# Packed expert table and a later placing in a three-layer mixture-of-experts kernel on one Trainium2 core

## The chip, the cores and the metric

The kernel runs on one core of a Trainium2 chip. The metric is device time in microseconds (us) of one execution.

The engines are named as in the profile: PE is TensorE (PEld its weight loads, PEq or PEldq the instructions that its sequencer handles alone, such as register work and waits), DVE is VectorE, ACT is ScalarE, POOL is GpSimd, SP is SyncE. L1562 is line 1562 of the kernel before.

## The reference

Input `x` is 4 sequences of 512 tokens with 256 values. Three layers follow each other: a feed-forward block, an attention block and the feed-forward block again, each added to `x`. The change touches only the expert part of the feed-forward block:

```python
def _L0_ffn_ref(hidden_states, ...):            # E = 16 experts, K = 6 of them per token, I = 176, SI = 352
    ...
    x = x + ao                                  # causal softmax attention, 16 heads
    h = rmsnorm(x, ln2_w)
    t = h.reshape(-1, d)
    probs = jax.nn.softmax(t @ gate_w.T, axis=-1)
    topv, topi = jax.lax.top_k(probs, K)
    topv = topv / jnp.sum(topv, axis=-1, keepdims=True)
    cw = jnp.zeros((T, E), t.dtype).at[jnp.arange(T)[:, None], topi].add(topv)
    g = jnp.einsum('td,eid->eti', t, eg_w)
    u = jnp.einsum('td,eid->eti', t, eu_w)
    routed = jnp.einsum('eti,edi,te->td', jax.nn.silu(g) * u, ed_w, cw)
    shared = jax.nn.silu(t @ sg_w.T) * (t @ su_w.T) @ sd_w.T
    return x + (routed + shared).reshape(b, s, d)
...
x = x + 0.5 * _L0_ffn_ref(_layernorm(x), ...)
x = x + _L0_attn_ref(_layernorm(x), ...)
x = x + 0.5 * _L0_ffn_ref(_layernorm(x), ...)
```

## The kernel before, in words

The 2048 tokens are 16 tiles of 128. A layer of the feed-forward kind is a norm phase, an attention phase and the expert phase `moe_phase`; the expert phase has the tag f1m in the first layer and f2m in the third. Barriers stand between phases. Every engine has a program of its own, written out in order, and semaphores join them.

An expert phase has these stages.

1. Norm, gate logits, softmax, the six largest of 16 per token, and each token's rank within its experts. A token takes part in six experts, so it has six slots. The slots of an expert are padded to whole tiles of 128; `SLOT_TILES` = 111 tiles are always worked.
2. The shared experts, one token tile at a time (`shared_up`, `shared_turn`, `shared_down` on PE, `shared_silu` and `shared_hi` on ACT, `shared_part` on DVE), 16 iterations. Woven into iterations 8 to 15 is the placing of the tokens. For each token tile and each of its six slots, DVE makes a one-hot of the place within the slot tile (`hot_a`, 128 wide, by compare), POOL makes the difference of the slot tile's number to 0..110 (`hot_e`, 111 wide, f32, L1434), ACT turns it into its absolute value and then into `relu(id - id * |difference|)`, which is the token's number where the difference is 0 and 0 elsewhere (`name_tokens`, `hot_b`, L1679 and L1684), and PE multiplies `hot_a` by `hot_b` into one bank, which collects the token number of every slot (`place_tokens`, L1531). Each buffer has `HOT` = 4 copies. DVE turns the bank into `rows` (`slot_rows`, L1896), the row indices for the gathers.
3. `turn_table` and `tile_rows` give a table by slot tile: `expert1` (expert number plus 1), `w_slot` (which of the `W_SLOTS` = 10 places in SBUF holds the expert's weights) and `y_tile` (where the result goes).
4. The tile loop, 111 iterations. POOL gathers the 128 token rows of a slot tile (`gather`, L1411). PE does in iteration i: `turn_h(i-2)` (two transposes, L1562), `turn_z(i+1)` (two transposes, L1540), `up(i)` (six matmuls of 352 columns), `down(i-3)` (five of 256 columns). `turn_h(i)` waits for the semaphore `gated` of tile i, which DVE's `gate_up(i)` raises; `up(i)` waits for DVE's `z_low(i)` and for the weights. ACT copies the rounded parts, makes the silu, and issues the store of a finished tile (`store_out`, L1664). SP fetches the weights of the experts in order and raises `w_ready` by 1 per expert.
5. The returns. For each k of 6, POOL waits (L1452) until the tiles of expert 10 + k are stored, and then gathers 16 tiles of rows back (`bring_back`, L1421). DVE adds the 96 gathered tiles to `x` with the tokens' factors (`add_back`, L1980), all of them after its work of the tile loop. The ring of gather buffers has 72 places.

Where the change reads the table, at the head of each iteration on PE:

```python
e1 = pe.value_load(expert1[0:1, i:i + 1], min_val=1, max_val=EXPERTS)
where[i] = pe.value_load(w_slot[0:1, 0, i:i + 1], min_val=0, max_val=W_SLOTS - 1)
```

Of the kernel before, what the change touches and what calls it, by code (L numbers as in the profile page):

```python
# [24 lines left out]
P = 128  # L25
# [23 lines left out]
W_SLOTS = 10  # L49
# [1152 lines left out]
def moe_phase(nc, tag, y, x, consts, drams, out_dram):  # L1202
# [4 lines left out]
    with ExitStack() as ctx:  # L1207
# [30 lines left out]
        expert1 = sb("expert1", [1, SLOT_TILES], I32)  # L1238
        y_tile = sb("y_tile", [1, SLOT_TILES], I32)
        tile_end = sb("tile_end", [1, EXPERTS], I32)  # L1240
        w_slot = sb("w_slot", [1, 2, SLOT_TILES], I32)
        w_slot_f = sb("w_slot_f", [1, 2, SLOT_TILES])
# [51 lines left out]
        which_tile = over("which_tile", [P, TILES, TOPK])  # L1294
        hot_a = over("hot_a", [P, HOT, TOPK, P], F16)
        hot_e = over("hot_e", [P, HOT, TOPK, SLOT_TILES])
# [29 lines left out]
        e_ready, e_abs = sem("e_ready"), sem("e_abs")  # L1326
# [30 lines left out]
        def _(sp):  # L1357
# [3 lines left out]
            def confirm(e):  # L1361
                sp.wait_ge(w_in[e % 4], 16 * (e // 4 + 1))
                sp.sem_inc(w_ready, 1)
# [17 lines left out]
            sp.wait_ge(experts_ready, 5)  # L1381
# [15 lines left out]
        def _(pool):  # L1397
# [31 lines left out]
            pool.wait_ge(loaded, 64)  # L1429
            pool.wait_ge(where_ready, 2)  # L1430
            for t in range(TILES):
                if t >= HOT:
                    pool.wait_ge(b_ready, t - HOT + 1)
                pool.tensor_tensor(hot_e[:, t % HOT, :, :], iota_tile.unsqueeze(1).to_broadcast([P, TOPK, SLOT_TILES]),  # L1434
                                   which_tile[:, t, :].unsqueeze(2).to_broadcast([P, TOPK, SLOT_TILES]),
                                   ALU.subtract).then_inc(e_ready, 1)
# [10 lines left out]
            pool.wait_ge(experts_ready, 5)  # L1447
# [10 lines left out]
        def _(pe):  # L1458
# [84 lines left out]
            def up(i, e1, slot):  # L1543
                pe.wait_ge(w_ready, e1)
                pe.wait_ge(x_split, i + 1)
                if i >= 2:
                    pe.wait_ge(gated, i - 1)
                e = bass.ds(slot, 1)
                for k in range(KT):
                    at = slice(P * k, P * k + P)  # L1550
                    cols = slice(2 * INNER * k, 2 * INNER * k + 2 * INNER)
                    low = slice(EXPERT_HI + 2 * INNER * k, EXPERT_HI + 2 * INNER * k + 2 * INNER)
                    last = product(pe, bank[:, R_U[i % 2], 0:2 * INNER], zT_hi[:, i % 2, at], zT_lo[:, i % 2, at],
                                   ws[:, e, cols], ws[:, e, low], k == 0, k == KT - 1)
                last.then_inc(up_done, 1)
# [58 lines left out]
            where = {}  # L1614
            turn_z(0)
            for i in range(SLOT_TILES + 3):
                if i < SLOT_TILES:
                    e1 = pe.value_load(expert1[0:1, i:i + 1], min_val=1, max_val=EXPERTS)
                    where[i] = pe.value_load(w_slot[0:1, 0, i:i + 1], min_val=0, max_val=W_SLOTS - 1)
                if 0 <= i - 2 < SLOT_TILES:  # L1620
                    turn_h(i - 2)
                if i + 1 < SLOT_TILES:
                    turn_z(i + 1)
                if i < SLOT_TILES:
                    up(i, e1, where[i])
                if i >= 3:
                    down(i - 3, where.pop(i - 3))

        @block.scalar
        def _(act):  # L1630
# [83 lines left out]
            act.wait_ge(experts_ready, 5)  # L1714
# [17 lines left out]
        def _(dve):  # L1732
# [127 lines left out]
            def hot(t):  # L1860
                if t >= HOT:
# [3 lines left out]
                                  ALU.is_equal).then_inc(a_ready, 1)  # L1865

# [12 lines left out]
            def tile_rows():  # L1879
                dve.wait_ge(table_turned, 1)  # L1880
                dve.tensor_scalar(expert1[:, :], table_ps[:, 0, 0:SLOT_TILES], float(EXPERTS - 1), 1.0, ALU.min,
                                  ALU.add).then_inc(experts_ready, 1)
# [7 lines left out]
                dve.tensor_tensor(w_slot[:, 0, :], w_slot_f[:, 0, :], w_slot_f[:, 1, :], ALU.add).then_inc(experts_ready, 1)  # L1890
# [8 lines left out]
            def y_shifts():  # L1899
                dve.wait_ge(experts_ready, 5)  # L1900
# [297 lines left out]
```

## Time and profile before

| | us |
|---|---|
| median of 3 runs | 3333.77 |
| lowest, highest | 3333.26, 3341.24 |
| the profiled execution | 3336.94 |
| its span in the profile | 3335.4 |

The profile is one execution. Busy time counts compute instructions only; what a sequencer does alone stands in rows with a "q" behind the engine's name and is not counted as busy. A releaser in brackets is inferred from semaphore events: it is the event that came last before the instruction, and need not be the one it waited for. The granted clock is given in shares of PE's full speed. The phase f1m begins near 756 us of the span and f2m near 2835 us.

### The profile page before, as it was taken

Reading aid. Unit: us, or ns where it says so; the run is one execution under the profiler, and the core shown is the slowest. Engines: PE = TensorE matmul, PEld = TensorE weight load, DVE = VectorE, ACT = ScalarE, POOL = GpSimd, SP = SyncE. Lnnn points to the kernel's source line nnn. Section 1 sums busy time; section 2 is a strip of 40 time slices with the busy share of each in tenths; the row PEclk is TensorE's granted clock in tenths of the full one; section 3 lists DMA queues with packets and bytes.
Section 4 is the critical chain, followed back from the end, with each engine's and each line's share of the span. In section 5 each row is a group of like instructions: output and inputs, shape, how many; then the busy total and the mean of one; then the engine's idle time right before and its main releaser. Section 6 shows DMA issues by size and latency. Waiting matters only on the chain. (4 is left out here: it accounts for less than half of the span.)

```text
span 3335.4 us, 60575 instructions
## 1 busy us (share of the span) xinstructions
PE 2854.0 (86%) x17738; PEld 2505.9 (75%) x17800; DVE 2097.9 (63%) x5092; ACT 1673.4 (50%) x4311; POOL 1613.2 (48%) x1890
## 2 busy tenths in 40 slices
PE   5999999987677717999999998699999998767771
PEld 4888888876677716888888887588888887667771
DVE  6555555556455567887888886655555554745555
ACT  4555555544433305676666765555555554433330
POOL 2535344443570676676676765223232322357067
PEclk9999999999999968999999999799999999889995
DMA  3424243112561421000000000100000000256143
GB/s 131 160 80 149 94 142 101 56 64 97 187 219 58 142 77 36 1 20 8 17 11 7 14 1 1 39 1 14 14 14 14 13 1 2 96 192 218 55 139 101
DMA packets 149678, 232.39 MB, mean 70 GB/s; under 512 B 17586, under 2 KB 123699, under 8 KB 142963
## 3 DMA queue, kind: packets, MB, share of 16 engines
q1 hardware_dynamic: 91936, 113.57, 10.1%
q0 software_dynamic: 25312, 85.55, 8.3%
q10 hardware_dynamic: 32114, 29.24, 2.6%
q8 instruction: 175, 2.87, 0.4%
q14 instruction: 141, 1.15, 0.1%
HBM read 134.20 MB, written 94.11 MB: 68 GB/s over the span
## 5 line engine op out<-in xcount | busy, mean ns | idle before, releaser
L575 POOL TENSOR_TENSOR f2at_e<-f2at_e,f2at_rden 128x512 f32<-128x512 f32 (+3 forms) x256 | 176.3, 720 | 477.1 <-DVE f2at_rden L1019 477.1
L575 POOL TENSOR_TENSOR f1at_e<-f1at_e,f1at_rden 128x512 f32<-128x512 f32 (+3 forms) x256 | 176.3, 718 | 369.1 <-DVE f1at_rden L1019 361.0
L575 POOL TENSOR_TENSOR aa_e<-aa_e,aa_rden 128x512 f32<-128x512 f32 (+3 forms) x256 | 214.1, 864 | 138.4 <-DVE aa_rden L1026 138.4
L848 ACT ACTIVATE f1at_e<-f1at_s_ps,f1at_nmax 128x512 f32<-128x512 f32 (+3 forms) x256 | 132.7, 525 | 126.4 <-DVE f1at_nmax L993 126.4
L848 ACT ACTIVATE f2at_e<-f2at_s_ps,f2at_nmax 128x512 f32<-128x512 f32 (+3 forms) x256 | 132.7, 525 | 126.2 <-DVE f2at_nmax L993 126.2
L993 DVE TENSOR_REDUCE f1at_nmax<-f1at_s_ps 128x1 f32<-128x512 f32 (+3 forms) x256 | 113.2, 483 | 101.3 <-PE f1at_s_ps L701 101.3
L993 DVE TENSOR_REDUCE f2at_nmax<-f2at_s_ps 128x1 f32<-128x512 f32 (+3 forms) x256 | 113.1, 483 | 100.0 <-PE f2at_s_ps L701 99.9
L1010 DVE CUSTOM_DVE_ANT_0 aa_e<-aa_s_ps,block_mask 128x384 f32<-128x384 f32 (+3 forms) x256 | 120.5, 490 | 72.4 <-PE aa_s_ps L86 64.6
L1036 DVE TENSOR_TENSOR f2at_pt_lo<-f2at_t_ps,f2at_pt_hi 128x384 fp32r<-128x384 f32 (+1 forms) x192 | 103.7, 595 | 96.3 <-ACT f2at_pt_hi L866 96.3
L1036 DVE TENSOR_TENSOR f1at_pt_lo<-f1at_t_ps,f1at_pt_hi 128x384 fp32r<-128x384 f32 (+1 forms) x192 | 103.6, 595 | 96.2 <-ACT f1at_pt_hi L866 96.2
L972 DVE SCALAR_TENSOR_TENSOR aa_relu_z<-aa_exp_z,aa_relu_z 128x512 f32<-128x512 f32 x128 | 155.1, 1212 | 6.2 <-ACT aa_relu_z L837 6.2
L585 POOL TENSOR_TENSOR aa_loc<-aa_loc,aa_rden 128x512 f32<-128x512 f32 x64 | 93.0, 1453 | 73.0 <-DVE aa_rden L1030 73.0
L873 ACT ACTIVATE f2at_ao_hi<-f2at_pv_ps 128x512 fp32r<-128x512 f32 x64 | 38.3, 598 | 168.7 <-PE f2at_proj_ps L86 106.6
L873 ACT ACTIVATE f1at_ao_hi<-f1at_pv_ps 128x512 fp32r<-128x512 f32 x64 | 38.3, 598 | 167.8 <-PE f1at_proj_ps L86 106.6
L1985 DVE TENSOR_TENSOR f1m_hT_lo<-f1m_bank,f1m_hT_hi 128x256 fp32r<-128x256 f32 x111 | 47.1, 424 | 108.3 <-ACT f1m_hT_hi L1659 108.3
L1421 POOL DMA_INDIRECT f2m_zg<-yrows,f2m_y_row x80 | 103.0, 1287 | 25.4 <-issue 19.8
L1985 DVE TENSOR_TENSOR f2m_hT_lo<-f2m_bank,f2m_hT_hi 128x256 fp32r<-128x256 f32 x111 | 47.1, 424 | 108.0 <-ACT f2m_hT_hi L1659 107.0
L1421 POOL DMA_INDIRECT f1m_zg<-yrows,f1m_y_row x80 | 100.6, 1257 | 26.9 <-issue 19.5
L84 PE MATMUL f1at_proj_ps<-f_hT_hi,f1at_wqk_hi 128*128 128x512 f32 x256 | 112.2, 438 | 0.0
L84 PE MATMUL f2at_proj_ps<-f_hT_hi,f2at_wqk_hi 128*128 128x512 f32 x256 | 112.0, 438 | 0.0
L591 POOL TENSOR_TENSOR aa_e<-aa_e,aa_loc 128x128 f32<-128x128 f32 x256 | 109.4, 459 | 5.0
L826 ACT ACTIVATE aa_qk<-aa_proj_ps 128x512 f32<-128x512 f32 x128 | 76.4, 602 | 64.6 <-PE aa_proj_ps L86 64.6
(538 smaller groups left out, 11690.5 us busy)
## 6 DMA issues: line engine op xcount, KB each, us to landing
yrows<-f1at_zero SPq DMA_DIRECT2D x21, 1792.0 KB, 8.9
wsplit<-f1at_split_cut POOLq DMA_DIRECT2D x16, 1088.0 KB
f1m_ws<-wsplit SPq DMA_DIRECT2D x16, 1088.0 KB, 7.4
f2m_ws<-wsplit SPq DMA_DIRECT2D x16, 1088.0 KB, 7.4
yrows<-f1m_yo ACTq DMA_DIRECT2D x111, 128.0 KB
yrows<-f2m_yo ACTq DMA_DIRECT2D x111, 128.0 KB
f1at_split_raw<-wraw_in POOLq DMA_DIRECT2D x18, 608.0 KB, 6.3
wshared<-f1at_split_cut POOLq DMA_DIRECT2D x2, 1088.0 KB
```

The source lines that it names most:

```text
L84: pe.matmul(out, a_hi, b_hi, start=first, stop=False, skip_group_check=shared_bank)
L575: last = pool.tensor_tensor(w, w, rden[:, n % 2, int(linear), i:i + 1].to_broadcast([P, WIDTH[i]]), ALU.mult)
L585: pool.tensor_tensor(loc[:, n % 2, :, :], loc[:, n % 2, :, :], rden[:, n % 2, 0, :].unsqueeze(2).to_broadcast([P, TPS, P]), ALU.mult).then ...
L591: last = pool.tensor_tensor(w, w, loc[:, n % 2, i, :], ALU.add)
L848: last = act.activation(e[:, buf, E_AT[i]:E_AT[i] + WIDTH[i]], s_ps[:, (SU * n + unit) % S_BANKS, start:start + WIDTH[i]], ACT.Exp, bias=n ...
L873: act.activation(ao_hi[:, n % GROUP, :], pv_ps[:, 0, :], ACT.Copy).then_inc(ao_hi_done, 1)
L972: dve.scalar_tensor_tensor(out=relu_z[:, j, :], in0=exp_z[:, j, :], scalar=1.0, in1=relu_z[:, j, :], op0=ALU.min, op1=ALU.add).then_inc(ph ...
L993: last = dve.tensor_reduce(nmax[:, n % 2, i:i + 1], s_ps[:, (SU * n + unit) % S_BANKS, start:start + WIDTH[i]], AX.X, ALU.max, negate=True)
L1010: last = dve.tensor_tensor_reduce(e[:, n % 2, E_AT[i]:E_AT[i] + WIDTH[i]], s_ps[:, LINEAR_BANK[unit], start:start + WIDTH[i]], block_mask[ ...
L1036: dve.tensor_tensor(pt_lo[:, at], t_ps[:, unit, 0:w], pt_hi[:, at].bitcast(F32), ALU.subtract).then_inc(t_split, 1)
L1421: pool.indirect_dma_start(out=ring(n), out_offset=None, in_=yrows[0:1 + P * TILES * (last + 1), :], in_offset=bass.IndirectOffsetOnAxis(ap ...
L1985: dve.tensor_tensor(hT_lo[:, i % 2, :], bank[:, R_H[i % 2], 0:2 * P], hT_hi[:, i % 2, :].bitcast(F32), ALU.subtract).then_inc(h_split, 1)
```

## The change

- PE's two tables become one of 37 words (`packed`), a word for three slot tiles with 8 bits each: 16 times the expert plus the slot plus 1. PE loads a word every third iteration and takes its tile's 8 bits out with register operations. They serve as the threshold of `w_ready` as they are, SP raising `w_ready` by 16 per expert; the low four bits less 1 are the slot, whose range is no longer checked at run time.
- DVE makes the packed table in `tile_rows`, with one operation less and three chained ones more.
- POOL's differences are gone. `hot_e` is now a compare on DVE in f16, made right behind `hot_a` of the same token tile. ACT's Abs is gone, and its Relu scales the one-hot by the token's number.
- PE places two token tiles in iterations 9 to 15 instead of 8 to 15, each pair one iteration later than before, and the last pair behind `shared_down(15)`.

```diff
-            def confirm(e): ... sp.sem_inc(w_ready, 1)
+            def confirm(e): ... sp.sem_inc(w_ready, 16)
...
-            pool.wait_ge(loaded, 64)
-            pool.wait_ge(where_ready, 2)
-            for t in range(TILES):
-                if t >= HOT:
-                    pool.wait_ge(b_ready, t - HOT + 1)
-                pool.tensor_tensor(hot_e[:, t % HOT, :, :], iota_tile.unsqueeze(1).to_broadcast([P, TOPK, SLOT_TILES]),
-                                   which_tile[:, t, :].unsqueeze(2).to_broadcast([P, TOPK, SLOT_TILES]),
-                                   ALU.subtract).then_inc(e_ready, 1)
...
-            def up(i, e1, slot):
-                pe.wait_ge(w_ready, e1)
+            def up(i, ready, slot):
+                pe.wait_ge(w_ready, ready)
...
-                if t >= PLACE_AFTER:
-                    place_tokens(2 * (t - PLACE_AFTER))
-                    place_tokens(2 * (t - PLACE_AFTER) + 1)
+                if t > PLACE_AFTER:
+                    place_tokens(2 * (t - PLACE_AFTER) - 2)
+                    place_tokens(2 * (t - PLACE_AFTER) - 1)
             shared_down(TILES - 1)
-            pe.wait_ge(experts_ready, 5)
+            place_tokens(TILES - 2)
+            place_tokens(TILES - 1)
+            pe.wait_ge(experts_ready, 4)
...
                 if i < SLOT_TILES:
-                    e1 = pe.value_load(expert1[0:1, i:i + 1], min_val=1, max_val=EXPERTS)
-                    where[i] = pe.value_load(w_slot[0:1, 0, i:i + 1], min_val=0, max_val=W_SLOTS - 1)
+                    if i % PACKED == 0:
+                        n = i // PACKED
+                        held = [pe.value_load(packed[0:1, n:n + 1], min_val=65793, max_val=(1 << 24) - 1)]
+                    ready = (held[0] >> (8 * (i % PACKED))) & 255
+                    where[i] = nc.s_assert_within(
+                        (ready & 15) - 1, 0, W_SLOTS - 1,
+                        skip_runtime_bounds_check_because="tile_rows packs a slot below W_SLOTS, plus 1, in these bits")
...
             def name_tokens(t0):
                 for t in (t0, t0 + 1):
                     act.wait_ge(e_ready, t + 1)
-                    act.activation(hot_e[:, t % HOT, :, :], hot_e[:, t % HOT, :, :], ACT.Abs).then_inc(e_abs, 1)
-                for t in (t0, t0 + 1):
-                    act.wait_ge(e_abs, t + 1)
                     if t >= HOT:
                         act.wait_ge(hot_used, t - HOT + 1)
                     act.activation(hot_b[:, t % HOT, :, :], hot_e[:, t % HOT, :, :], ACT.Relu,
-                                   bias=token_id[:, t:t + 1], scale=minus_id[:, t:t + 1]).then_inc(b_ready, 1)
+                                   scale=token_id[:, t:t + 1]).then_inc(b_ready, 1)
...
                 dve.tensor_tensor(hot_a[:, t % HOT, :, :], iota[:, :].unsqueeze(1).to_broadcast([P, TOPK, P]),
                                   in_tile[:, t, :].unsqueeze(2).to_broadcast([P, TOPK, P]),
                                   ALU.is_equal).then_inc(a_ready, 1)
+                dve.tensor_tensor(hot_e[:, t % HOT, :, :],
+                                  iota[:, 0:SLOT_TILES].unsqueeze(1).to_broadcast([P, TOPK, SLOT_TILES]),
+                                  which_tile[:, t, :].unsqueeze(2).to_broadcast([P, TOPK, SLOT_TILES]),
+                                  ALU.is_equal).then_inc(e_ready, 1)
...
-                dve.tensor_scalar(expert1[:, :], table_ps[:, 0, 0:SLOT_TILES], float(EXPERTS - 1), 1.0, ALU.min,
-                                  ALU.add).then_inc(experts_ready, 1)
...
-                dve.tensor_tensor(w_slot[:, 0, :], w_slot_f[:, 0, :], w_slot_f[:, 1, :], ALU.add).then_inc(experts_ready, 1)
+                done(dve.scalar_tensor_tensor(out=w_slot_f[:, 2, :], in0=w_slot_f[:, 0, :], scalar=17.0,
+                                              in1=w_slot_f[:, 1, :], op0=ALU.mult, op1=ALU.add))
+                settled()
+                field = w_slot_f[:, 2, :].rearrange("o (n k) -> o k n", k=PACKED)
+                done(dve.scalar_tensor_tensor(out=packed_f[:, 0, :], in0=field[:, 2, :], scalar=256.0,
+                                              in1=field[:, 1, :], op0=ALU.mult, op1=ALU.add))
+                settled()
+                done(dve.scalar_tensor_tensor(out=packed_f[:, 1, :], in0=packed_f[:, 0, :], scalar=256.0,
+                                              in1=field[:, 0, :], op0=ALU.mult, op1=ALU.add))
+                settled()
+                dve.tensor_scalar(packed[:, :], packed_f[:, 1, :], 65793.0, None, ALU.add).then_inc(experts_ready, 1)
```

## Rows read from the trace of the kernel before

**Rows 1.** The page, part 1: busy us, share of span

```profile
PE 2854.0 (86%) x17738; PEld 2505.9 (75%) x17800; DVE 2097.9 (63%) x5092; ACT 1673.4 (50%) x4311; POOL 1613.2 (48%) x1890
```

**Rows 2.** Busy us (x instructions) of PE, PEld, DVE, ACT, POOL; clock, DMA

```profile
884.00:1183.00 299.00, 236.00 (x1614) 216.24 (x1612) 172.22 (x570) 104.43 (x320) 162.51 (x174) 1.00 0.49 153
...
2884.00:2948.00 64.00, 43.08 (x312) 39.17 (x311) 33.55 (x61) 31.78 (x49) 25.36 (x17) 0.89 0.00 1
```

**Rows 3.** L1562 from 878 to 1178: durations in ns, idle time before it

```profile
L1562 PE MATMUL f1m_bank<-ident,f1m_h x218: 272/276/323, 878.1 to 1177.1; 128*128 128x128 f32 x109
...
  DVE f1m_h L1965: 124.2, 184
```

**Rows 4.** Timeline of PE in the f1m loop: start, us, operation [idle before]

```profile
1001.53 0.41 PE L1562 MATMUL f1m_bank<-ident,f1m_h 128*128 128x128 f32 x2 [0.49 <-DVE f1m_h L1965]
...
1003.43 0.28 PE L1574 MATMUL f1m_bank<-f1m_ws,f1m_hT_hi 128*128 x1
1004.19 0.41 PE L1562 MATMUL f1m_bank<-ident,f1m_h 128*128 128x128 f32 x2 [0.48 <-DVE f1m_h L1965]
```

**Rows 5.** PE's sequencer, lines 1618 and 1619, in the same iteration

```profile
L1618 PEldq TENSOR_LOAD <-f1m_expert x1: 310/310/310, 1002.8 to 1002.8; - x1
L1618 PEldq FUSED_REGOPS  x1: 151/151/151, 1003.1 to 1003.1; - x1
...
L1619 PEldq SEQ_ASSERT  x1: 18/18/18, 1004.0 to 1004.0; - x1
```

**Rows 6.** Timeline of PE at tile 110, the last with value loads

```profile
1176.91 0.41 PE L1562 MATMUL f1m_bank<-ident,f1m_h 128*128 128x128 f32 x2 [0.58 <-DVE f1m_h L1965]
...
1178.81 0.38 PE L1562 MATMUL f1m_bank<-ident,f1m_h 128*128 128x128 f32 x2
```

**Rows 7.** Timeline of PE in the f1m placing stage

```profile
816.88 0.47 PE L1531 MATMUL f1m_bank<-f1m_hot_b,f1m_hot_a 128*128 128x111 f16 x6 [1.46 <-ACT f1m_hot_b L1684]
...
818.00 0.41 PE L84 MATMUL f1m_bank<-f1m_sh,f1m_hTT_hi 128*128 128x352 f32 x1
...
823.29 0.47 PE L1531 MATMUL f1m_bank<-f1m_hot_b,f1m_hot_a 128*128 128x111 f16 x6 [1.72 <-ACT f1m_hot_b L1684]
```

**Rows 8.** The one-hot tiles of f1m: ns min/median/max

```profile
L1679 ACT ACTIVATE f1m_hot_e<-f1m_hot_e x16: 746/750/754, 814.5 to 859.5; 128x666 f32<-128x666 f32 x16
L1684 ACT ACTIVATE f1m_hot_b<-f1m_hot_e,f1m_cst x16: 927/930/931, 815.8 to 860.9; 128x666 f16<-128x666 f32 x16
...
L1863 DVE TENSOR_TENSOR f1m_hot_a<-f1m_iota,f1m_in_tile x16: 939/949/2077, 803.4 to 856.3; 128x768 f16<-128x768 f16 x16
```

**Rows 9.** Lines 1452 (ahead of each k) and 1980 (the sums)

```profile
L1452 POOL TENSOR_TENSOR f1m_one<-f1m_one x6: 182/183/183, 1089.7 to 1218.2; 1x1 f32<-1x1 f32 x6
...
L1980 DVE SCALAR_TENSOR_TENSOR x<-f1m_zg,f1m_cw_of,x x80: 471/472/486, 1183.4 to 1240.2; 128x256 f32<-128x256 f32 x80
```

**Rows 10.** Timeline of POOL behind the f1m loop

```profile
1189.73 24.64 POOL L1421 DMA_INDIRECT f1m_zg<-yrows,f1m_y_row  x1 [0.30 <-DVE x L1980]
1214.68 0.95 POOL L1421 DMA_INDIRECT f1m_zg<-yrows,f1m_y_row  x1 [0.30 <-issue]
```

**Rows 11.** Address computation of PE's sequencer at line 84

```profile
L84 PEldq FUSED_REGOPS  x319: 46/46/51, 885.7 to 1178.7; - x160
```

**Rows 12.** Timeline of DVE in the f1m placing stage

```profile
806.30 0.51 DVE L1757 TENSOR_TENSOR f1m_s_h<-f1m_bank,f1m_s_silu_t 128x352 f32<-128x352 f32 x1
...
807.53 4.05 DVE L1863 TENSOR_TENSOR f1m_hot_a<-f1m_iota,f1m_in_tile 128x768 f16<-128x768 f16 x2
...
823.10 1.81 DVE L1863 TENSOR_TENSOR f1m_hot_a<-f1m_iota,f1m_in_tile 128x768 f16<-128x768 f16 x2
...
864.34 0.27 DVE L1896 SCALAR_TENSOR_TENSOR f1m_rows<-f1m_bank,f1m_pad_part 128x111 int32<-128x111 f32 x1
```

**Rows 13.** Timelines of DVE and of ACT in the same iteration as rows 4

```profile
1002.74 0.41 DVE L1956 TENSOR_TENSOR f1m_zT_lo<-f1m_bank,f1m_zT_hi 128x256 fp32r<-128x256 f32 x1
...
1003.33 0.32 ACT L1653 ACTIVATE f1m_silu<-f1m_bank 128x176 f32<-128x176 f32 x1 [0.69 <-PE f1m_bank L86]
```

More of the change, by code:

```diff
@@ L48 @@
 ZG, YO, HOT, LANDED = 56, 4, 4, 16
-W_SLOTS = 10
+W_SLOTS, PACKED = 10, 3
 RING = TILES + ZG
@@ L1237, in moe_phase @@
         table = sb("table", [P, 2])
-        expert1 = sb("expert1", [1, SLOT_TILES], I32)
+        packed = sb("packed", [1, SLOT_TILES // PACKED], I32)
         y_tile = sb("y_tile", [1, SLOT_TILES], I32)
         tile_end = sb("tile_end", [1, EXPERTS], I32)
-        w_slot = sb("w_slot", [1, 2, SLOT_TILES], I32)
-        w_slot_f = sb("w_slot_f", [1, 2, SLOT_TILES])
+        w_slot_f = sb("w_slot_f", [1, 3, SLOT_TILES])
+        packed_f = sb("packed_f", [1, 2, SLOT_TILES // PACKED])
         rows = sb("rows", [P, SLOT_TILES], I32)
@@ L1293, in moe_phase @@
         in_tile = over("in_tile", [P, TILES, TOPK], F16)
-        which_tile = over("which_tile", [P, TILES, TOPK])
+        which_tile = over("which_tile", [P, TILES, TOPK], F16)
         hot_a = over("hot_a", [P, HOT, TOPK, P], F16)
-        hot_e = over("hot_e", [P, HOT, TOPK, SLOT_TILES])
+        hot_e = over("hot_e", [P, HOT, TOPK, SLOT_TILES], F16)
         hot_b = over("hot_b", [P, HOT, TOPK, SLOT_TILES], F16)
@@ L1325, in moe_phase @@
         table_ready, table_turned = sem("table_ready"), sem("table_turned")
-        e_ready, e_abs = sem("e_ready"), sem("e_abs")
+        e_ready = sem("e_ready")
         a_ready, b_ready, hot_used = sem("a_ready"), sem("b_ready"), sem("hot_used")
@@ L1362, in confirm @@
                 sp.wait_ge(w_in[e % 4], 16 * (e // 4 + 1))
-                sp.sem_inc(w_ready, 1)
+                sp.sem_inc(w_ready, 16)
             sp.dma_start(cst[:, :], cst_in).then_inc(loaded, 16)
@@ L1380, in _ @@
             sp.wait_ge(rows_ready, 1)
-            sp.wait_ge(experts_ready, 5)
+            sp.wait_ge(experts_ready, 4)
             for e in range(RESIDENT_FIRST, EXPERTS):
@@ L1446, in _ @@
             pool.wait_ge(y_rows_ready, 1)
-            pool.wait_ge(experts_ready, 5)
+            pool.wait_ge(experts_ready, 4)
             for k in range(TOPK):
@@ L1613, in _ @@
             pe.wait_ge(rows_ready, 1)
-            where = {}
+            where, held = {}, []
             turn_z(0)
@@ L1624, in _ @@
                 if i < SLOT_TILES:
-                    up(i, e1, where[i])
+                    up(i, ready, where[i])
                 if i >= 3:
@@ L1713, in _ @@
                     name_tokens(2 * (t - PLACE_AFTER))
-            act.wait_ge(experts_ready, 5)
+            act.wait_ge(experts_ready, 4)
             act.sem_inc(stored_tiles, 1)
@@ L1899, in y_shifts @@
             def y_shifts():
-                dve.wait_ge(experts_ready, 5)
+                dve.wait_ge(experts_ready, 4)
                 done(dve.tensor_tensor(shift[:, :], shift[:, :], e_row, ALU.add))
```

## The prediction

> **What bounds the kernel now.** The page comes first. TensorE is busy 86% of the span [rows 1], but that is an average over five phases of different kinds. The change touches only the two expert phases, f1m and f2m, so I cut out their stretches. In the tile loop PE is busy 236.0 of 299.0 us, DVE 172.2, ACT 104.4 and POOL 162.5 [rows 2]. The loop is PE's, then, with a hole in every iteration.
>
> The hole. The 109 iterations of `turn_h` from 878.1 to 1176.9 us (its second transpose starts at 1177.1) give 298.8/108 = 2.77 us each, and the profile puts the idle time before it down mostly to DVE's `f1m_h` [rows 3]. By the code that can't be the releaser. `turn_h(i-2)` waits for `gated` of tile i-2, and DVE made that a whole iteration earlier; the product that ends just before is that of the next tile. What also ends just before is PE's own sequencer. One iteration starts at 1001.53, its last matmul at 1003.43, and the next iteration at 1004.19 [rows 4]; at the 0.12 us from one matmul of `down` to the next it could have started at 1003.55. Meanwhile the sequencer begins the first value load at 1002.8, the second load comes behind it, and the second range check starts at 1004.0 [rows 5]. So of the 2.66 us the sequencer spends 1.3 on two loads with their checks and 1.35 on everything else. It has no slack. The trace also has the counter-test: behind tile 110 no loads are left, and there `turn_h` follows the last matmul without a gap, 1176.91 to 1178.81, 1.90 us without the two z transposes [rows 6]. The array's own iteration is thus 1003.55 - 1001.53 = 2.02 us, say 2.03, and 0.74 us of each 2.77 are the sequencer's.
>
> The stage before it. From iteration 9 of the shared experts to 15, PE repeats: the first placing of a pair starts at 816.88 and the next at 823.29, 6.41 us. Of that PE works from 818.00 to 823.29 - 1.72 = 821.57; then it waits for ACT's `hot_b` [rows 7]. ACT's row is the reason: two Abs (0.75), two Relu (0.93), in series behind `shared_hi` and ahead of the placing [rows 8].
>
> The end. The returns of expert 10 (k=0) begin at 1089.7, those of k=5 at 1218.2, and the last sum starts at 1240.2 [rows 9]. Ninety-six gathers at 0.95 + 0.30 us, 1.26 with the wait ahead of each, are 121 us of Pool's queue, and one gather takes 24.64 us while DVE adds without a break from 1183.4 on [rows 10]. So the end of the phase hangs on when tile `tile_end[10]` is stored, not on when the loop ends.
>
> **Part by part.**
>
> *Packed table.* PE now loads one word in three tiles. Per tile the sequencer loses 0.65 us twice and gains 0.65/3 = 0.22 back, plus a shift, masks and a subtraction. No row has these; the nearest are the `FUSED_REGOPS` of 46 ns (an address) [rows 11] and of 151 ns (a range check) [rows 5]. I take 0.15. Sequencer per tile: 1.35 + 0.22 + 0.15 = 1.72 us, under the array's 2.03. A tile with a load needs 1.35 + 0.65 + 0.15 = 2.15, 0.12 more than the array. Today the sequencer starts its loads 0.75 us before the array is through [rows 4, 5], so a lead of that much is possible and covers it; were there none, it would cost 0.12/3 x 77 x 2 = 6 us. (The Trainium skill, "TensorE: Matmul & The Clock Gate", the part on the array's architecture, gives TensorE a queue of 64 instructions, more than the 30 of a tile: by that page the lead can be a whole tile and the 6 us are 0; the 0.75 us seen agree with it as far as they go.) The `confirm` of SP in steps of 16 is the same number of instructions.
>
> What is next late? I went round the other engines at 2.03 us. `up(i)` needs `z_low(i)`, which ends at 1003.15, 1.62 us after the start of iteration i-1; it is wanted at 2.41. ACT's z and h copies, its y_tile load, the store and the silu end at 1003.65, 2.12 us after the start, and its next work is due at 2.47 [rows 13]. DVE works 172/299 x 2.77 = 1.6 us a tile. Pool's gather is 1.26. All fit, none by much, so I take 2.08 us, bounds 2.00 (array with fuller queue) and 2.46 (below). From the first `turn_h` to the first return are 211.6 us in f1m, 76.5 tiles, and about as many in f2m (77.6 at 2.77): 77 x 0.69 = **53 us** a phase.
>
> *Later placing, compares on DVE.* `hot_a` is 768 columns at 0.87 us start to start (two in 1.81, one alone 0.94) [rows 12]. The f16 `hot_e` compare is the same form with 666 columns: in proportion 0.75, with a fixed part that does not shrink 0.77 us. A pair of token tiles costs DVE 2 x (0.87 + 0.77) = 3.28 us. The rest of a part of DVE (gate, low, add) is 806.30 to 807.53, 1.23 us [rows 12]. So DVE's part is 4.51 us, PE's work 3.57 + 2 x 0.47 = 4.5 with each tail, which the next matmul overlaps, so rather 4.0 [rows 7], ACT's about 2.5, since its Relu takes 0.75 (like Abs) to 0.93. Since the placing is one iteration late, PE's order no longer waits inside an iteration: DVE becomes the bound with 4.51 against 6.41.
>
> Taking Pool away matters too: `hot_a` next to Pool's `hot_e` took up to 2.08 us instead of 0.94 [rows 8]. Hots 2 and 3 took 4.05 us before [rows 12] and would take 3.28 with their compares; 0 and 1, with less of Pool beside them, lose what those gain, so that stretch is even. `tile_rows` loses one operation of 0.2 us and gets three chained ones (0.25 each): +0.6 on DVE, once.
> Laid out from there: iteration 8's work ends at 816.88 - 1.46 = 815.42 [rows 7], `up(10)` follows at once and not at 818.00, and ends about 2 us later. DVE's part 9 is then gate, low and add with their waits (1.8), `tile_rows` (1.75) and its pair (3.28): 824.1. Five parts more of 4.51: 846.7. The last low and add, `shared_down` and two placings 2.7, `slot_rows` 0.6: 850 us. Before, `rows` started at 864.34 [rows 12] and ended at 864.6. **14.6 us** a phase; bounds 8 (DVE waits for `hot_used` as well) and 18 (ends at PE's 4.0).
>
> *The end.* Everything up to the first return moves by 53 + 14.6. From there Pool has the same 96 gathers. The loop's remaining 93.7 us become 70, so some 56 returns are in when DVE begins adding, not 75: its unbroken run is 23 us instead of 30, and Pool is held about 17 us instead of 24: **7 us**.
>
> **Sum.** 14.6 + 53 + 7 = 75 us a phase, 150 in two. The profiled execution took 3336.9 (span 3335.4): 3187. It lies 3.2 us above the median of the runs, 3333.8, so the forecast is **3184 us**, -4.5%.
>
> **Rivals.**
> 1. The array paces the loop, 2.00 to 2.15 us a tile, as forecast: chance 0.62, own range 3165 to 3205.
> 2. Something else paces it at 2.2 to 2.5. Register work is the candidate: seven address computations a tile cost 46 ns each, and if each of them unpacks the word anew at 151 ns, that is 0.74 more, 1.72 + 0.74 = 2.46 [rows 5, 11]. Against: results of register work are kept in registers today (46 ns after a checked load). Gains 24 + 14.6 + 3 a phase: 3250; at 2.2 us, 3205. Chance 0.22.
> 3. The profile's releaser is right, the loads are only beside the wait for DVE, and the loop stays: 2 x 15 us, 3304. Against it the gapless iteration of [rows 6]. Chance 0.05.
> 4. DVE's denser work holds Pool's return gathers already in the loop, 1.26 becoming 1.5: 56 x 0.24 = 13 a phase, 3211. For it: the held gather of 24.64 us stands under DVE's sums. Against: the 72 gathers issued inside the loop next to DVE's work there show no such hold. Chance 0.08. (The Trainium skill, "SBUF — State Buffer", who interferes with whom, has DVE take the port it shares with GpSimd when both its inputs lie in SBUF. The sums do, the loop's operations read PSUM: by that rule this rival is worth nothing, by the bound above 26 us. The held gather agrees with it.)
> 5. Slower: the clock. The f1m loop runs at a granted 1.00 and the f2m placing, with PE waiting, at 0.89 [rows 2]. At the lower level, 1.2 GHz, the array's 2.03 becomes 4.06, more than the 2.77 of today. It decides once a third of the 222 tiles run so (150/(222 x 2.03) = 0.33); for half of them, 3409. Against: PE gets denser, and the clock is full in the loop already. Chance 0.03.
>
> Range: cases 1 and 4 and the lower half of 2, **3165 to 3230**. Faster by over 0.3% (10 us, about what a measurement here can tell): 1 to 4, 0.95 after a share for what I missed; same 0.02; slower 0.03.
>
> **What the profile after should show.** The value loads of PE: 37 a phase; `turn_h` to `turn_h` near 2.05 with hardly any idle time before it; if instead gaps stay and the sequencer's register rows have grown, it is rival 2; if gaps stay with few register rows, rival 3. `hot_a` 0.94 everywhere, `hot_e` 0.84 on DVE, DVE without idle time in the placing, period 4.5. First return near 1022 in f1m, k=1 to 5 at 20.3 us steps, then a held gather of some 17 us. The forecast fails first if ACT's queue (its load, check and store) or a store's landing sets the tile's pace; then `f1m_silu` would follow `up` late.

## The result, and the profile after

| | before | after |
|---|---|---|
| median of three runs | 3333.77 us | 3174.27 us (3172.35 to 3181.69) |
| profiled execution, span | 3336.9, 3335.4 us | 3174.27, 3172.7 us |
| ratio to before | 1 | 0.952, 95% interval [0.9489, 0.9552] |

The forecast was 3184 us. First part 1 of the page after, against [rows 1]:

```profile
PE 2811.0 (89%) x17738; PEld 2501.4 (79%) x17800; DVE 2112.4 (67%) x5128; ACT 1651.5 (52%) x4279; POOL 1542.7 (49%) x1858
```

TensorE does the same 17738 matmuls. VectorE has 36 instructions more, ACT and Pool 32 fewer each. Then the stretches, with the columns of [rows 2]: the two loops, the f1m placing with two pieces of its end, and the f2m placing.

```profile
866.00:1086.00 220.00, 216.98 (x1619) 214.95 (x1617) 170.79 (x571) 105.69 (x325) 142.35 (x153) 1.00 0.63 202
2866.00:3082.00 216.00, 215.91 (x1616) 214.69 (x1615) 171.19 (x571) 105.56 (x325) 139.51 (x151) 1.00 0.64 204
803.00:852.00 49.00, 41.01 (x317) 38.34 (x315) 41.46 (x79) 20.96 (x34) 0.00 (x0) 0.90 0.00 1
...
844.00:848.00 4.00, 3.35 (x24) 3.01 (x24) 4.00 (x7) 1.84 (x3) 0.00 (x0) 0.60 0.00 0
848.00:852.00 4.00, 3.39 (x21) 3.10 (x21) 0.85 (x3) 0.35 (x1) 0.00 (x0) 0.54 0.02 4
...
2805.00:2851.00 46.00, 40.16 (x320) 37.89 (x318) 41.65 (x80) 21.33 (x34) 0.00 (x0) 0.93 0.00 1
```

PE was busy 236.0 of 299.0 us; now it is busy 216.98 of 220.00. The hole is gone, and the same number of matmuls passes in three quarters of the time. In the placing Pool does nothing any more, and in its last 8 us in f1m the granted clock is 0.54 to 0.60, mostly the lower of its two levels, 1.2 GHz; PE had stood still for 2.22 us just before 844.02. The loop's `turn_h`, against [rows 3] (the last line is an idle time before it, in us and times):

```profile
L1554 PE MATMUL f1m_bank<-ident,f1m_h x222: 270/271/299, 866.0 to 1088.6; 128*128 128x128 f32 x111
...
L1554 PE MATMUL f2m_bank<-ident,f2m_h x222: 270/271/301, 2865.6 to 3084.5; 128*128 128x128 f32 x111
...
  issue: 0.7, 2
```

From the first to the last are 222.6 us for 110 periods in f1m, 2.02 us each; nearly all are 1.99, 1.99, 2.00 in turn. The idle time that was put down to DVE's `f1m_h` has gone, though DVE's work for it is untouched. The sequencer's loads, all of both phases:

```profile
L1614 PEldq TENSOR_LOAD <-f1m_packed x37: 297/303/507, 860.5 to 1080.7; - x37
L1614 PEldq TENSOR_LOAD <-f2m_packed x37: 295/302/377, 2859.7 to 3076.6; - x37
```

The one-hot tiles by their lines, against [rows 8]:

```profile
L1680 ACT ACTIVATE f1m_hot_b<-f1m_hot_e,f1m_cst x16: 839/850/852, 813.9 to 847.5; 128x666 f16<-128x666 f16 x16
...
L1859 DVE TENSOR_TENSOR f1m_hot_a<-f1m_iota,f1m_in_tile x16: 935/940/959, 803.1 to 845.8; 128x768 f16<-128x768 f16 x16
...
L1862 DVE TENSOR_TENSOR f1m_hot_e<-f1m_iota,f1m_which_tile x16: 832/834/847, 804.0 to 846.6; 128x666 f16<-128x666 f16 x16
```

The end of DVE's placing in its timeline, against the last of [rows 12]:

```profile
850.70 0.42 DVE L1764 SCALAR_TENSOR_TENSOR x<-f1m_bank,x 128x256 f32<-128x256 f32 x1 [2.44 <-PE f1m_bank L86]
851.83 0.33 DVE L1902 TENSOR_SCALAR f1m_pad_part<-f1m_bank,f1m_cst 128x111 f32<-128x111 f32 x1 [0.71 <-PE f1m_bank L1523]
852.20 0.27 DVE L1904 SCALAR_TENSOR_TENSOR f1m_rows<-f1m_bank,f1m_pad_part 128x111 int32<-128x111 f32 x1
```

`hot_a`'s longest fell from 2.08 to 0.96 us. DVE's parts start at 824.94, 829.43 and 833.92, 4.49 us apart with no idle time between, and at the very end DVE waits 2.44 and 0.71 us for PE. The end of f1m: the lines ahead of each k and of the sums, against [rows 9], and Pool's timeline, against [rows 10]:

```profile
L1444 POOL TENSOR_TENSOR f1m_one<-f1m_one x6: 182/183/183, 1023.9 to 1144.1; 1x1 f32<-1x1 f32 x6
...
L1988 DVE SCALAR_TENSOR_TENSOR x<-f1m_zg,f1m_cw_of,x x80: 471/482/486, 1092.1 to 1166.1; 128x256 f32<-128x256 f32 x80
```

```profile
1096.86 18.30 POOL L1421 DMA_INDIRECT f1m_zg<-yrows,f1m_y_row  x1 [0.30 <-issue]
```

Cut at the same events, the two profiled spans differ like this (us; a phase starts with its first DMA, `rows` is the end of the last operation of the placing, the first return is the line ahead of k=0, the end is the start of the last sum):

| stretch | f1m before | after | gain | f2m before | after | gain |
|---|---|---|---|---|---|---|
| start of the phase to `rows` | 107.9 | 96.0 | 11.9 | 113.7 | 93.0 | 20.7 |
| `rows` to the first return | 225.1 | 171.4 | 53.7 | 228.2 | 170.1 | 58.1 |
| first return to the last sum | 150.5 | 142.2 | 8.3 | 152.1 | 143.3 | 8.8 |

That is 73.9 and 87.6. The attention phase between them gained 2.8 us and the one ahead of f2m lost 2.4, which gives the 162.7 us of the spans but for 0.8.

### The profile page after: what moved, and what is told of

It reads as the page before. It is cut to its first block and busy times, and to the rows that moved or that the text cites. A ratio compares the mean times of both kernels' runs of the same rounds, so it can differ in the third digit from the quotient of the medians.

```text
span 3172.7 us, 60027 instructions
## 1 busy us (share of the span) xinstructions
PE 2811.0 (89%) x17738; PEld 2501.4 (79%) x17800; DVE 2112.4 (67%) x5128; ACT 1651.5 (52%) x4279; POOL 1542.7 (49%) x1858
## 5 line engine op out<-in xcount | busy, mean ns | idle before, releaser
L1036 DVE TENSOR_TENSOR f1at_pt_lo<-f1at_t_ps,f1at_pt_hi 128x384 fp32r<-128x384 f32 (+1 forms) x192 | 103.7, 595 | 95.7 <-ACT f1at_pt_hi L866 95.7
L873 ACT ACTIVATE f1at_ao_hi<-f1at_pv_ps 128x512 fp32r<-128x512 f32 x64 | 38.3, 598 | 168.9 <-PE f1at_proj_ps L86 106.6
L84 PE MATMUL aa_proj_ps<-aa_hT_hi,aa_wqk_hi 128*128 128x512 f32 x256 | 104.3, 407 | 3.5 <-DVE x L967 3.2
L1036 DVE TENSOR_TENSOR aa_pt_lo<-aa_t_ps,aa_pt_hi 128x384 fp32r<-128x384 f32 (+1 forms) x192 | 103.5, 594 | 5.3 <-ACT aa_pt_hi L866 3.7
L1421 POOL DMA_INDIRECT f2m_zg<-yrows,f2m_y_row x80 | 93.9, 1174 | 25.4 <-issue 21.0
L1421 POOL DMA_INDIRECT f1m_zg<-yrows,f1m_y_row x80 | 93.8, 1172 | 25.4 <-issue 21.0
```

The costliest lines, as they stand in the source:

```text
L84: pe.matmul(out, a_hi, b_hi, start=first, stop=False, skip_group_check=shared_bank)
L873: act.activation(ao_hi[:, n % GROUP, :], pv_ps[:, 0, :], ACT.Copy).then_inc(ao_hi_done, 1)
L1036: dve.tensor_tensor(pt_lo[:, at], t_ps[:, unit, 0:w], pt_hi[:, at].bitcast(F32), ALU.subtract).then_inc(t_split, 1)
L1421: pool.indirect_dma_start(out=ring(n), out_offset=None, in_=yrows[0:1 + P * TILES * (last + 1), :], in_offset=bass.IndirectOffsetOnAxis(ap ...
```

## The experiments

The kernels ran in three groups, on chips where the kernel before had medians of 3332.14 (e1 to e4), 3336.64 (e5 to e8) and 3335.42 us (e9 to e12); the ratios, with 95% intervals, are against those.

**The two halves of the change.** e1_table has the packed table with the placing of before; e2_place has the placing and the compares with two loads a tile.

> The packed table alone, on the placing stage of the kernel before. Theory (PE's sequencer paced the tile loop, the array paces it now): turn_h to turn_h 2.0 us as in the changed kernel, the placing stage 6.4 us an iteration as before, and the two gains add up. From the two profiles, rows to the first return took 53.7 us less in f1m and 58.1 in f2m, and the returns 8.3 and 8.8: 129 us less than before, 3205 us. Rival (the releaser that the profile named is right and it was POOL and ACT, freed by the new placing, that sped up the loop): loop stays at 2.77 us, 3334 us.

> The later placing and the compares on DVE alone, with the two value loads a tile of the kernel before. Theory: placing stage as in the changed kernel, 4.5 us an iteration, 12 us less in f1m and 12 to 21 in f2m (there the clock in that stage differed), loop at 2.77 us: 3301 to 3310 us. Rival as for the table alone: loop near 2.0 us, 3175 to 3200 us.

e1_table: 3203.86 us, 0.9607 [0.9591, 0.9623]. e2_place: 3300.18 us, 0.9900 [0.9884, 0.9917]. That is 128 and 32 us, together the 160 of the change: the gains of the halves add up. `turn_h` of both in f1m, e1_table and then e2_place:

```profile
L1562 PE MATMUL f1m_bank<-ident,f1m_h x222: 270/271/292, 882.6 to 1102.2; 128*128 128x128 f32 x111
```

```profile
L1554 PE MATMUL f1m_bank<-ident,f1m_h x222: 272/273/327, 862.7 to 1163.0; 128*128 128x128 f32 x111
...
  DVE f1m_h L1960: 117.8, 179
```

219.6 against 300.3 us for the same 110 periods. With its two loads e2_place has the whole wait "for DVE" back, though its DVE work in the loop is that of after.

**One load in every tile.** This measures what one load costs the sequencer.

```diff
-                    if i % PACKED == 0:
+                    if True:
```

> The changed kernel with the packed word loaded for every tile instead of every third: one value load a tile. Theory: the sequencer then needs 1.35 + 0.65 + 0.15 = 2.15 us a tile, just over the array's 2.0, so turn_h to turn_h becomes 2.15 (2.05 to 2.25), gaps come back before turn_h, and the time is 77 x 0.15 x 2 = 23 us more: 3197 us (3182 to 3212). Rival (anything but the sequencer paces the loop, loads are beside it): 3174 us.

3227.42 us, 0.9685 [0.9669, 0.9701]: the direction held, the size was missed. The line of `turn_h` and PE's timeline:

```profile
L1554 PE MATMUL f1m_bank<-ident,f1m_h x222: 270/273/305, 864.3 to 1118.2; 128*128 128x128 f32 x111
```

```profile
1000.84 0.41 PE L1554 MATMUL f1m_bank<-ident,f1m_h 128*128 128x128 f32 x2
1001.08 0.38 PE L1532 MATMUL f1m_bank<-ident,f1m_zg 128*128 128x128 f32 x2
1001.49 0.42 PE L84 MATMUL f1m_bank<-f1m_ws,f1m_zT_hi 128*128 x1
```

253.9/110 = 2.31 us a period (2.33 over the middle of the loop), not 2.15; in the kernel after the step from the z transposes to `up` is 0.14 us (1002.35 to 1002.49), here 0.41. With the 0.65 us of a load as the prediction took it from [rows 5], an estimate, all but the load costs the sequencer 2.33 - 0.65 = 1.68 us a tile. With the load in every third tile it needs 1.68 + 0.22 = 1.90.

**A gap between the sums.** The sums of the return run without a break while a gather of Pool stands. Here each sum waits for the one before it.

```diff
-                if k:
-                    dve.wait_ge(x_summed, c - TILES + 1)
+                if c:
+                    dve.wait_ge(x_summed, c)
```

> The changed kernel, with every sum of the returns waiting for the sum before it, so that DVE's run has a gap behind each instruction. Theory (DVE's unbroken run of sums keeps POOL's gather from being issued): the held gather of 18.3 us is gone in both phases, the sums take some 0.5 to 0.6 us each instead of 0.40 but catch up with the gathers, and the phase ends when 96 gathers at 1.26 us are through: 17 us less a phase, 3140 us. Rival (the held gather waits for something else, a full queue or the landing of earlier ones): it stays, 3174 us or a little more.

3143.39 us (3141.01 to 3148.93), 0.9431 [0.9414, 0.9448]. No gather between the loop and the last sum takes over 1.21 us:

```profile
L1444 POOL TENSOR_TENSOR f1m_one<-f1m_one x6: 183/184/393, 1020.7 to 1124.4; 1x1 f32<-1x1 f32 x6
...
L1988 DVE SCALAR_TENSOR_TENSOR x<-f1m_zg,f1m_cw_of,x x80: 475/484/544, 1088.8 to 1147.3; 128x256 f32<-128x256 f32 x80
```

```profile
1094.20 1.21 POOL L1421 DMA_INDIRECT f1m_zg<-yrows,f1m_y_row  x1 [0.30 <-issue]
```

First return to last sum is 126.6 us instead of 142.2. The sums themselves became slower, 0.58 us from start to start instead of 0.40, and it didn't matter.

**How often a gap is needed.** The same wait at every 8th, 16th and 32nd sum (n in the diff), the wait of after at the others.

```diff
+                if c % n == 0 and c:
+                    dve.wait_ge(x_summed, c)
-                if k:
+                elif k:
                     dve.wait_ge(x_summed, c - TILES + 1)
```

> The changed kernel with a wait for the sum before only at every eighth sum, so that DVE's run breaks up into pieces of some 3.2 us. Theory (the gather is let in at the first gap of DVE): no gather is held longer than about 3.5 us, but each one issued during the run takes that long, some seven instead of seventeen: 3155 to 3165 us, between the kernel with a gap at every sum (3143) and the changed one (3174). Rival (any gap ends the hold for good, or the chain slows DVE only): 3143 us or 3174 us.

> The kernel after with a wait for the sum just before at every sixteenth sum only. Theory A, a gather of GpSimd is held once VectorE has run its sums without a gap for 4 to 5 us, and is let go at the next gap: 16 sums last 6.4 to 7.7 us, so one gather in each of three stretches is held 2 to 3 us, 7 of the 17 us a phase stay, and the time is 3154 (3149 to 3160). Rival B, a gap anywhere near is enough, as it seemed with a gap at every eighth sum: no gather over 1.7 us, 3143 to 3147.

> The same with the wait at every thirty-second sum only. Theory A: the gather that starts 4.8 us into the sums is held until the gap after the thirty-second, some 8 us, and one more in the stretch behind it some 5 us, so 13 of 17 us stay and the time is 3167 (3162 to 3172). Rival B, one gap frees the gathers for good: 8 us stay, 3156. Rival C, the hold has to do with the count of sums that are ready and not with gaps: one gather of 18 us as before, 3174.

e8_gap8: 3146.38 us, 0.9427 [0.9408, 0.9446], as good as a gap at every sum; my expectation missed it. e10_gap16: 3161.33 us, 0.9470 [0.9455, 0.9484], just above theory A's range and well outside rival B's. e11_gap32: 3170.88 us, 0.9508 [0.9493, 0.9522], inside theory A's range; its time alone can't be told from that of the kernel after, but its trace has two gathers of 7 to 8 us in f1m and not one of 18, which rules out rival C. Pool's longest gathers in f1m, for every 8th, 16th and 32nd:

```profile
1097.90 1.28 POOL L1421 DMA_INDIRECT f1m_zg<-yrows,f1m_y_row  x1 [0.31 <-issue]
```

```profile
1096.89 2.46 POOL L1421 DMA_INDIRECT f1m_zg<-yrows,f1m_y_row  x1 [0.30 <-issue]
...
1102.62 3.26 POOL L1421 DMA_INDIRECT f1m_zg<-yrows,f1m_y_row  x1 [0.31 <-issue]
...
1109.14 3.26 POOL L1421 DMA_INDIRECT f1m_zg<-yrows,f1m_y_row  x1 [0.30 <-issue]
```

```profile
1097.80 7.21 POOL L1421 DMA_INDIRECT f1m_zg<-yrows,f1m_y_row  x1 [0.30 <-issue]
...
1108.29 8.01 POOL L1421 DMA_INDIRECT f1m_zg<-yrows,f1m_y_row  x1 [0.30 <-issue]
```

At most one gather is caught in a stretch of sums, and it is let go at the stretch's end; in f2m the first stretch of e10_gap16 catches none. In f1m the first caught one starts 4.8 us after the first sum with gaps at 16 (sums from 1092.08), 6.4 with gaps at 32 (from 1091.45), 4.8 in the kernel after (4.0 in its f2m) and 6.4 before (from 1183.38). The f2m of the kernel before has the earliest, 3.2 us after its first sum:

```profile
L1980 DVE SCALAR_TENSOR_TENSOR x<-f2m_zg,f2m_cw_of,x x80: 473/476/544, 3265.8 to 3327.5; 128x256 f32<-128x256 f32 x80
```

```profile
3268.98 26.22 POOL L1421 DMA_INDIRECT f2m_zg<-yrows,f2m_y_row  x1 [0.31 <-DVE x L1980]
```

Earlier gathers pass, and a stretch of 8 sums is over in some 3.4 us (33 in 13.92), so hardly any is caught, and what is caught is soon let go (at most 1.68 us, in f2m). That fits a gap at every 8th being enough.

**The long iterations.** In f1m two periods of the loop are long, 3.78 and 3.69 us. DVE's timeline after names a store whose output buffer it wants back, while the weights still load:

```profile
881.97 0.42 DVE L1980 COPY f1m_yo<-f1m_bank 128x256 f32<-128x256 f32 x1 [2.81 <-DMA yrows<-f1m_yo]
```

e5_yo8 gives the kernel after eight of these buffers (`YO` 4 to 8), e7_gap_yo8 gives them to e4_gap.

> The changed kernel with eight output buffers instead of four in the tile loop. In its profile two iterations of f1m take 3.78 and 3.69 us instead of 2.0, while DVE's copy waits for the landing of a store and the expert weights load; the prediction had no such term. Theory (four buffers are too few for a slow store once a tile takes 2.0 us): both are gone, some 4 us off f1m and 1 off f2m, 3169 us. Rival (the stores or the DMA engines themselves are behind, buffers only shift the wait): 3174 us, the long iterations come a little later.

> The chained sums and the eight output buffers together on the changed kernel, as the best version so far. The two touch different stretches, so their gains should add: 31 us of the chained sums and some 5 of the buffers, 3138 us. If the stores are what is behind, 3143 us, as with the chained sums alone.

e5_yo8: 3178.87 us, 0.9527 [0.9511, 0.9543]; e7_gap_yo8: 3154.65 us, 0.9460 [0.9446, 0.9474], no better than e4_gap and rather worse (the two intervals just touch). Neither time was as the theory had it. Yet in e5_yo8 the long iterations are gone:

```profile
L1554 PE MATMUL f1m_bank<-ident,f1m_h x222: 270/271/273, 866.8 to 1084.5; 128*128 128x128 f32 x111
...
L1904 DVE SCALAR_TENSOR_TENSOR f1m_rows<-f1m_bank,f1m_pad_part x1: 274/274/274, 853.2 to 853.2; 128x111 int32<-128x111 f32 x1
...
L1444 POOL TENSOR_TENSOR f1m_one<-f1m_one x6: 182/183/349, 1027.8 to 1145.0; 1x1 f32<-1x1 f32 x6
```

217.7 us instead of 222.6. The kernel after is the longest of its kind: the f1m loops of e1_table, e4_gap, e6_early, e8_gap8, e10_gap16 and e11_gap32, all with four buffers and one to three long iterations, took 219.6 to 222.4 us, those of e7_gap_yo8 and e9_yo8_confirm4 217.8 and 217.6, so the buffers are worth 2 to 5 us there. The first return comes later all the same, 174.6 us instead of 171.7 behind `rows`, from here on the start of its operation. ScalarE confirms a store in iteration i for tile i - 5 - YO, and the returns wait for the confirmed count: eight buffers put it four tiles, 8 us, back. In e9_yo8_confirm4 the lag is four again, with eight buffers; e12_best has eight buffers, a lag of two and the gap at every 8th sum.

```diff
-                if i >= 5 + YO:
-                    confirm_store(i - 5 - YO)
-            for i in range(SLOT_TILES - YO, SLOT_TILES):
+                if i >= 5 + LAG:
+                    confirm_store(i - 5 - LAG)
+            for i in range(SLOT_TILES - LAG, SLOT_TILES):
                 confirm_store(i)
```

> The kernel after with eight output buffers as in e5_yo8, but ScalarE confirms a store four tiles after it and not eight. In e5_yo8 the two long iterations had gone (the loop's transposes of h ran 217.6 us instead of 222.5) and yet the first return came 174.6 us after the rows of the placing, against 171.7: the confirmation that the returns wait for was written as i - 5 - YO, so it fell four tiles, 8 us, behind. Theory: with the lag back at four the first return comes 166.6 us after the rows in the first phase and 168.6 in the second, 5 and 2 us ahead of the kernel after, and the time is 3167 (3163 to 3171), ratio about 0.950. Rival, eight buffers cost something else: first return still above 171, 3174 to 3180.

> The kernel after with three edits: a wait for the sum just before at every eighth sum (as e8_gap8, 3146), eight output buffers, and the store of a tile confirmed two tiles after it. Theory: against e8_gap8, where the first return came 168.9 and 173.2 us after the rows, it comes 4 us (two tiles) sooner than e9's 166.6 and 168.6, so at 162.6 and 164.6, and as GpSimd's steps of 20 to 21 us set the rest, both phases end sooner by that: 3146 - 6.3 - 8.6 = 3131 (3126 to 3137), ratio 0.938. Rival, a store has not landed four us after its issue while the weights load, ScalarE stands at the confirmation and the loop's period grows with it: 3140 to 3146.

e9_yo8_confirm4: 3169.92 us, 0.9500 [0.9484, 0.9515], the first return 166.6 and 169.1 us behind `rows`, close to the theory. Its interval overlaps that of the kernel after, and the same stretch took 168.8 to 173.3 us in the two phases of e8_gap8, e10_gap16 and e11_gap32, with four buffers: the gain stands clear only in the f1m of the trace, and not in the time. e12_best: 3158.74 us, 0.9483 [0.9463, 0.9504]: the rival happened, and more strongly than I priced it. The end of its first long wait in ScalarE's timeline, and the line of its `turn_h`:

```profile
882.87 0.38 ACT L1659 ACTIVATE f1m_hT_hi<-f1m_bank 128x256 fp32r<-128x256 f32 x1 [3.91 <-DMA yrows<-f1m_yo]
```

```profile
L1555 PE MATMUL f1m_bank<-ident,f1m_h x222: 270/271/421, 867.3 to 1097.8; 128*128 128x128 f32 x111
```

While weights load, some stores take about 8 us to land, twice what a lag of two tiles allows. The chain of waits of e4_gap has one in f2m (start, us, what), that of e8_gap8 three, of 7.73 to 8.18 us:

```profile
2856.37 8.29 DMA yrows<-f2m_yo
```

ScalarE then stands in order at the confirmation with the copies of h and z behind it, and the period is 6.51 us. The loop takes 230.5 us instead of 222.6, and the first return comes 175.6 us behind `rows`, against 168.9 in e8_gap8.

**The later placing by itself.** e6_early leaves the compares on DVE and puts the placing back into iterations 8 to 15:

```diff
-                if t > PLACE_AFTER:
-                    place_tokens(2 * (t - PLACE_AFTER) - 2)
-                    place_tokens(2 * (t - PLACE_AFTER) - 1)
+                if t >= PLACE_AFTER:
+                    place_tokens(2 * (t - PLACE_AFTER))
+                    place_tokens(2 * (t - PLACE_AFTER) + 1)
             shared_down(TILES - 1)
-            place_tokens(TILES - 2)
-            place_tokens(TILES - 1)
```

> The changed kernel with the placing where it was before (iterations 8 to 15, ahead of shared_down(15)), the compares staying on DVE. Theory (DVE's work of 4.5 us paces the iteration, and PE has room enough for either order): period still 4.5 us, only the last pair is serial with shared_down, 1 to 2 us a phase: 3177 us. Rival (the later placing is what keeps PE from waiting inside the iteration, as the prediction said): period 5.5 us or more, 8 x 1 us a phase, 3190 us or more.

3178.85 us, 0.9532 [0.9516, 0.9549]. No difference from the kernel after can be measured. But the period is neither the 4.5 us of my theory nor the 5.5 of the rival. PE's placings in e6_early, and two in the kernel after:

```profile
821.74 0.47 PE L1523 MATMUL f1m_bank<-f1m_hot_b,f1m_hot_a 128*128 128x111 f16 x6 [0.34 <-ACT f1m_hot_b L1678]
822.48 0.47 PE L1523 MATMUL f1m_bank<-f1m_hot_b,f1m_hot_a 128*128 128x111 f16 x6 [0.27 <-ACT f1m_hot_b L1678]
...
826.66 0.47 PE L1523 MATMUL f1m_bank<-f1m_hot_b,f1m_hot_a 128*128 128x111 f16 x6 [0.34 <-ACT f1m_hot_b L1678]
```

```profile
827.53 0.79 PE L1523 MATMUL f1m_bank<-f1m_hot_b,f1m_hot_a 128*128 128x111 f16 x12
...
832.03 0.79 PE L1523 MATMUL f1m_bank<-f1m_hot_b,f1m_hot_a 128*128 128x111 f16 x12
```

In the old order PE waits for ACT's `hot_b` before each of the two token tiles and takes 4.92 us a pair; further pairs start at 831.96, 836.88, 841.80 and 846.72. DVE has its 4.5 us from 826.68 to 840.18, while it is ahead of PE, and then 4.92 too (its first rows):

```profile
820.04 0.52 DVE L1751 TENSOR_TENSOR f1m_s_h<-f1m_bank,f1m_s_silu_t 128x352 f32<-128x352 f32 x1 [3.05 <-PE f1m_bank L86]
...
826.68 0.51 DVE L1751 TENSOR_TENSOR f1m_s_h<-f1m_bank,f1m_s_silu_t 128x352 f32<-128x352 f32 x1
...
831.16 0.50 DVE L1751 TENSOR_TENSOR f1m_s_h<-f1m_bank,f1m_s_silu_t 128x352 f32<-128x352 f32 x1
```

So the later order does save PE's wait, 0.4 us a pair. The end of the stage takes most of it back: in the last 8 us before `rows` the granted clock is 1.00 in both phases of e6_early and 0.57 and 0.79 in the kernel after. In the profiles with the later order the last `hot_e` starts 5.6 us ahead of `rows` where that clock is 0.57 and 4.1 to 4.4 us where it is 0.79 or more. From the start of the phase to `rows` e6_early takes 95.1 us in both phases; the kernel after takes 95.7 and 92.8. That is 0.8 us a phase on average, too little for these times to tell.

The best of these is e4_gap or e8_gap8 (0.9431 and 0.9427, not told apart): 1% faster than the kernel after.

## Why the prediction was right, and where not

The total (3184 against 3174) came out within its range, and for the reason given: case 1, the array paces the loop. But several terms were off, and they partly cancel.

- **What bounds the loop.** Right. The sequencer's two loads were the hole; e1_table and e2_place show it from both sides.
- **The loop, 53 us a phase.** Measured 53.7 and 58.1. The period was 1.99 us where I took 2.08, so 77 x 0.78 = 60 would have been due; in f1m two long iterations for a store's landing (3.5 us together) and a few short waits took part of it back. That 53 was met in f1m is luck: a period forecast too long and a wait left out cancel. "The forecast fails first if ... a store's landing sets the tile's pace" named the right place: it set the pace in single tiles, not in the loop.
- **The sequencer's 1.72 us a tile.** Mis-sized. I took "everything else" as 1.35, from one iteration of 2.66 us; over the loop it is 2.77 - 1.30 = 1.47, and the unpacking is then 1.68 - 1.47 = 0.21, not 0.15 (both estimates rest on 0.65 us a load). The tile with a load needs 2.33, not 2.15. The result held because the lead covers it: periods of 1.99, 1.99 and 2.00 show no third tile that is longer, and the last load of f1m starts at 1080.7, 1.2 us ahead of its iteration's `turn_h` at 1081.87, where 0.33 are needed. (The queue of 64 instructions that the Trainium skill, "TensorE: Matmul & The Clock Gate", the part on the array's architecture, gives TensorE would allow a lead of a whole tile; the trace shows some half a tile and agrees as far as it goes.) But the mean, 1.90, leaves 0.1 us under the array's 2.0, not the 0.3 that I counted.
- **Rival 2, register work.** The unpacking did not multiply: the slot's number is kept in a register, and the address computations stayed at 46 ns.
- **The placing, 14.6 us a phase.** Measured 11.9 and 20.7. DVE's part of 4.51 was 4.49, `hot_e` 0.83 for 0.84, Relu 0.85 inside 0.75 to 0.93. `rows` was forecast to end at 850 and ended at 852.5. The parts ended at 847.4 for 846.7; the term that failed is the tail behind them, 5.1 us where I added 2.7 + 0.6. The clock is most of it, at 0.54 to 0.60 there: nine matmuls of the last `shared_down` take 2.06 us and twelve of the placing 1.33, against 1.16 and 0.79 at the full clock, 1.4 us together. In f2m the stage had taken longer before (granted clock 0.89 against 0.97 in f1m) and took less after (0.93 against 0.90). I had used f1m for both; the spread of 8.8 us between the phases goes with it, though no run here holds the clock fixed, so that is argued and not shown.
- **"Since the placing is one iteration late, PE's order no longer waits inside an iteration."** The wait did go, but it was small: e6_early, with the old order, needs 4.92 us instead of 4.49 a pair, and its time can't be told from that of the kernel after. What gave nearly all of the 32 us of e2_place is that DVE makes the one-hot and ACT and Pool lost work; no run separates ACT's share from Pool's.
- **The end, 7 us.** Measured 8.3 and 8.8. First return at 1023.9 (forecast near 1022), steps of 20.2 us where no gather is held, the first 21.4 (20.3), held gather 18.30 us (17).
- **Rival 4.** Nothing of it: Pool's gathers inside the denser loop take 0.95 us as before. The hold needs the sums. (The Trainium skill, "SBUF — State Buffer", who interferes with whom, has a DVE instruction with two inputs in SBUF contend with a GpSimd instruction that reads SBUF, the second being blocked for the length of the first.) The sums have both inputs in SBUF, the loop's operations don't, and a gather reads its row numbers there: on which operations hold it the trace agrees. But it was held for 18.30 us under sums 0.40 us apart, some 45 of them and not one, and the gathers just before it passed in 0.94 to 1.28 us under the same sums. Why it is caught so late and kept so long stays open.

## What to carry to other kernels

Before moving work off the engine that the profile names as releaser, lay the sequencer's loads and the last matmul beside the gap: replacing two value loads a tile by one in three tiles gave 128 us here. When a buffer count also appears in an index of another wait, changing it moves two things; e5_yo8 looked like "no gain" until the second was put back. And a stage that several engines share is worth what its slowest engine has left: taking ACT's and Pool's work away gave nearly all of the placing's gain, PE's later order about 1 us a phase.

## What was not expected of the hardware

- Unbroken sums of VectorE from SBUF to SBUF catch a gather of GpSimd only 3.2 to 6.4 us in, and keep it until the next gap: 24.64 and 26.22 us before, 18.30 after, 6.4 to 8.0 us with a gap at every 32nd sum, 2.5 to 3.3 at every 16th, none above 1.7 at every 8th. One wait per eight sums gave 0.9% of the time, about 30 us.
- With the weights loading, some stores of the output rows took about 8 us to land; in e12_best, where ScalarE waits for them, the last such wait in f1m ends at 972.33, and the loop runs to 1097.8.
- A value load costs TensorE's sequencer about 0.65 us, while unpacking a slot from a register costs some 0.21 us a tile; both are estimates, from [rows 5] and from the periods of 2.77 us with two loads a tile and 2.33 with one.
